# Index groups 12 to 15 of a vision tower worked out in earlier ticks of the VectorE program

## What was changed

Other ticks for four of the sixteen index groups.

Groups 4 to 11 keep their ticks. Group 12 is started in tick 19 instead of 21, group 13 in 20 instead of 23, group 14 in 22 instead of 25, group 15 in 24 instead of 27; each is wrapped one tick later. Nothing else changes.

```diff
 TICKS = 2 * NI
-STEP_TICKS = (1, 4, 8, 9, 12, 13, 17, 18, 21, 23, 25, 27)
+STEP_TICKS = (1, 4, 8, 9, 12, 13, 17, 18, 19, 20, 22, 24)
```

## The computation

```python
# second stage: sine and cosine from a table of 1024 entries, 64 neurons a token
theta = x[..., None, :] / (1.0 + jnp.abs(W)) + B_param
idx = jnp.mod(jnp.round(theta * (1024 / (2 * pi))), 1024).astype(jnp.int32)
cos_sum = jnp.sum(cos_t[idx] * attn_cos, axis=-1)
sin_sum = jnp.sum(sin_t[idx] * attn_sin, axis=-1)
out = silu(cos_sum @ proj_cos_w.T + sin_sum @ proj_sin_w.T)
...
# fourth stage ("the last attention"): 8 heads of 16
scores = jnp.einsum('bqhd,bkhd->bhqk', q, k) / jnp.sqrt(16.0)
attn = jax.nn.softmax(scores, axis=-1)
```

## The kernel as it stood

| | |
|---|---|
| time, median of 3 runs | 2935.71 us (2932.0 to 2938.29) |
| the profiled execution | time 2933.7 us, span 2932.0 us, mean granted clock 0.807 |
| TensorE busy | 2150.3 us (73%) |
| VectorE busy | 2097.7 us (72%) |
| ScalarE busy | 1680.4 us (57%) |
| GpSimd busy | 703.2 us (24%) |
| chain that ended last | PE 38%, DVE 24%, issue 13%, ACT 12%, POOL 7% |

### Its profile

How to read it: one execution, slowest core, us unless ns; L and a number is a source line. 1 busy time by engine, 2 the same in 40 slices (tenths; PEclk the granted TensorE clock), 3 DMA queues, 4 the chain that set the end, 5 groups by cost and what they waited for, 6 DMA issues and landing times.

```text
span 2932.0 us, 55603 instructions
## 1 busy us (share of the span) xinstructions
PE 2150.3 (73%) x20869; PEld 1417.9 (48%) x20869; DVE 2097.7 (72%) x4261; ACT 1680.4 (57%) x1526; POOL 703.2 (24%) x547
## 2 busy tenths in 40 slices
PE   3577776777777776777677777767777868677678
PEld 2434453545454454545354545444454535256467
DVE  2588878786878687886878787878788686733233
ACT  0275767565747566666656575756566666633233
POOL 1113221222313041313122221313041211113044
PEclk6687879796878788887879787888788785868589
DMA  7613030302122130303030212112030000047455
GB/s 93 71 13 49 7 46 7 49 10 38 21 30 30 13 46 13 46 13 45 3 50 10 38 21 37 22 21 38 13 46 1 9 1 5 6 126 170 112 144 150
DMA packets 166505, 121.86 MB, mean 42 GB/s; under 512 B 40343, under 2 KB 157015, under 8 KB 166224
## 3 DMA queue, kind: packets, MB, share of 16 engines
q1 hardware_dynamic: 127632, 91.57, 20.4%
q0 software_dynamic: 14336, 14.46, 1.9%
q10 hardware_dynamic: 24256, 12.00, 1.6%
HBM read 95.64 MB, written 23.02 MB: 40 GB/s over the span
## 4 chain that ended last, share of the span: by engine, by line
PE 38%; DVE 24%; issue 13%; ACT 12%; POOL 7%; DMA 2%; SPq 1%; ACTq 1%; DVEq 0%; POOLq 0%
DVE kbuf L846 6%; PE psum L1415 6%; ACT trig_buf L1208 6%; PE psum L1480 6%; PE psum L1589 5%; PE psum L1605 4%; POOL rstd L559 3%; DVE m L913 3%; ACT trig_buf L1275 3%; DVE bn L774 2%; DVE kbuf L854 2%; PE psum L1400 2%; DVE x_room L787 2%; PE psum L1435 1%; PE psum L1653 1%
## 5 line engine op out<-in xcount | busy, mean ns | idle before, releaser
L1208 ACT ACTIVATE trig_buf<-kbuf 128x2320 f32<-128x2320 int16 x512 | 1067.7, 2134 | 124.6 <-PE psum L1480 91.9
L1480 PE MATMUL psum<-trig_buf,trig_w 128*32 128x290 f32 x8192 | 693.4, 466 | 133.2 <-ACT trig_buf L1208 127.3
L846 DVE TENSOR_SCALAR kbuf<-x2T,lut_s,lut_b 128x580 int16<-128x580 f32 x1024 | 620.6, 667 | 6.9 <-ACT x2T L1171 6.9
L1480 PEld LDWEIGHTS psum<-trig_buf,trig_w 128*32 128x32 f32 x8192 | 238.2, 120 | 447.0 <-ACT trig_buf L1208 230.7
L856 DVE TENSOR_SCALAR kbuf<-kbuf 128x4640 int16<-128x4640 int16 x256 | 354.5, 1385 | 8.8
L1415 PE MATMUL psum<-packed_room,patch_w_room 96*128 96x143 f32 x1024 | 211.6, 384 | 89.3 <-POOL packed_room L583 81.8
L1415 PEld LDWEIGHTS psum<-packed_room,patch_w_room 96*128 96x128 f32 x1024 | 199.2, 276 | 103.8 <-POOL packed_room L583 83.3
L1275 ACT ACTIVATE trig_buf<-psum 73x1160 f32<-73x1160 f32 (+1 forms) x128 | 145.0, 1133 | 182.0 <-PE psum L1589 181.8
L556 POOL TENSOR_SCALAR ve<-mv 116x5 f32<-116x5 f32 x80 | 29.6, 370 | 857.6 <-DVE mv L779 857.4
L1589 PE MATMUL psum<-qk_room 32*73 32x145 f32 (+1 forms) x2048 | 146.9, 426 | 113.2 <-ACT trig_buf L1275 110.0
L913 DVE TENSOR_REDUCE m<-psum 73x8 f32<-73x1160 f32 (+1 forms) x128 | 173.7, 1357 | 71.1 <-PE psum L1571 71.1
(11 more groups left out here) (337 smaller groups left out, 3464.9 us busy)
## 6 DMA issues: line engine op xcount, KB each, us to landing
patch_room<-in_x_dram SPq DMA_DIRECT2D x192, 143.0 KB, 4.3
patch_room<-in_x_dram SPq DMA_DIRECT2D x192, 142.3 KB, 6.0
expert_rows<-pad_rows SPq DMA_DIRECT2D x58, 129.0 KB, 7.4
patch_room<-in_L_ffn_W_dram SPq DMA_DIRECT2D x14, 256.0 KB, 3.5
trig_w<-in_L_ffn_W_dram SPq DMA_DIRECT2D x13, 256.0 KB, 3.3
patch_room<-expert_rows SPq DMA_DIRECT2D x12, 258.0 KB, 4.6
trig_w<-expert_rows SPq DMA_DIRECT2D x11, 258.0 KB, 4.3
patch_room<-in_L_ffn_W_dram ACTq DMA_DIRECT2D x10, 256.0 KB
```

The costliest lines, as they stand in the source:

```text
L846: i = v.tensor_scalar(kbuf[:, b, 1, j], x2T[:, :], lut_s[:, n:n + 1], lut_b[:, n:n + 1], ALU.mult, ALU.add)
L1208: a.activation(trig_buf[:, g % 2, cs], kbuf[:, g % KB, cs], ACT.Sin, bias=MINUS_PI, scale=FROM_LUT).then_inc(t_act, 1)
L1480: i = mm(acc_ps[32 * j:32 * j + 32, half, 0:HALF], trig_w[:, at:at + 32], trig_buf[:, g % 2, cs, j, HALF * half:HALF * half + HALF], start ...
```

## On the chip

Run time went up by 0.64%.

| | before | after |
|---|---|---|
| median | 2938.29 us (2932.0 to 2940.59, 5 runs) | 2954.66 us (2952.29 to 2963.63, 5 runs) |
| ratio after to before | | 1.0064, 95% interval 1.0041 to 1.0087 |
| span of the profiled execution | 2932.0 us | 2952.9 us |
| mean granted clock | 0.807 | 0.789 |
| busy: TensorE, VectorE, ScalarE | 2150.3, 2097.7, 1680.4 us | 2194.3, 2103.9, 1681.4 us |

The changed kernel is slower by 0.64%; of 2938 us that is 18.8 us, with 12.0 to 25.6 us by the interval. ScalarE and VectorE are busy for as long as before. TensorE is busy for 44 us more with the same 20869 matmuls, so more of their time fell into its lower clock.

A forecast was written before the change was run, and what follows sets the result against it. VectorE was taken to bound the kernel where the change acts. 15 chunks x 0.85 us gave 13 us more, less 2 to 3 us for the chunk without front work, about +11 us: 2946.5 us, range 2934 to 2962.

The forecast's parts named there:

- The first maximum starts some 3.5 us later and loses its wait: Before the first maximum on VectorE: group 13 and half of 14 run ahead, ending near 1276.1, so its 2.55 us wait goes.
- Four waits of 1.07 us at the end: Last four maxima have no index work between them; each waits 1.07 us for TensorE, adding 3.2 us a chunk.
- 0.7 us a chunk, 0.96 by walking through the spacings: Net loss a chunk around the maxima: 3.2 us of added waits less 2.55; 0.96 us by single spacings.
- The chunk without front work gives 2 to 3 us back: In the chunk without front work a longer wait should be there to fill, giving some 2 to 3 us back.
- The earlier sines buy nothing: The sines come earlier, but the softmax's scores (L1589) wait for the last maximum, so no time is gained.
- The rival, that the change fills all of the 71.1 us idle before the maxima: All idle before the maxima filled but four waits a chunk (64 us): 2929 us; faster was given 0.11.
- The worse case, that the clock falls in the new 3.5 us gap and lengthens the rounds: TensorE drops to its lower clock in the gap before the first maximum, lengthening the rounds; no size or own chance given.
- 15 x 0.85 us, less 2 to 3: Sum over 15 chunks where both kinds of work meet, 13 us more, less the chunk without front work: about +11 us.

## Looking back

### Why the prediction was right in its direction and its mechanism, and short in its size

**The main cause, stated outright:** eight times a chunk VectorE takes the maxima of a block of scores (L913), and TensorE can make the next block only then. With groups 14 and 15 mostly ahead of the maxima, nothing is left for VectorE to do between the last four of the eight maxima, and each waits 1.07 us for TensorE's transpose and next scores. Before, one did. That adds 3 x 1.07 us a chunk and takes away a single wait of 2.55 us. In the profiles the last maximum came 0.97 us later in a usual chunk, counted from the chunk's beginning on VectorE (L870), and over the 15 chunks concerned this way grew by 10.7 us (in three kernels with the old order it repeats to 2.5 us), of the 18.8 us (12.0 to 25.6) that the kernel lost. The other 8 us have no shown cause. With the moves of groups 14 and 15 undone that way was 2.4 us shorter than before, and the loss of 0.64% went to 0.12%, which isn't clear of zero. With only half a group moved ahead, into the 2.55 us wait, the kernel became faster: 2910.9 against 2938.7 us.

Point by point:

- **The first maximum starts some 3.5 us later and loses its wait.** Right: 77.12 us behind the chunk's L870, 73.61 before.
- **Four waits of 1.07 us at the end.** Right; the timeline shows exactly four.
- **0.7 us a chunk, 0.96 by walking through the spacings.** The walk was right (0.97). The plain sum of waits was too small. A group costs 4.03 us between maxima and 4.17 us outside them, so moving work out of the maxima also makes it dearer, by 0.2 us for a group and a half; and a maximum takes 1.28 us to the next start with work behind it, 1.36 with a wait. Walk through starts, not through sums of waits.
- **The chunk without front work gives 2 to 3 us back.** Right: its way to the last maximum went from 73.04 + 22.26 to 73.31 + 19.90 us, 2.1 us less. The forecast counted this chunk beside 15 others, though it is one of the 15: 14 x 0.85 less 2 to 3 is 9 to 10 us and not 11. That its 11 us met the 10.7 us of the profiles so closely is luck, as the 0.85 was too small by 0.12 and the count too large by one.
- **The earlier sines buy nothing.** Right: ScalarE's idle time before the sines fell from 124.6 to 45.9 us and the kernel got slower.
- **The rival, that the change fills all of the 71.1 us idle before the maxima.** It fell: that idle time is 77.1 us now.
- **The worse case, that the clock falls in the new 3.5 us gap and lengthens the rounds.** Half right. The clock did fall, behind 3.69 us of idle TensorE, and L1480 took 2.16 us instead of 1.19. It lengthened none of the rounds between the maxima, as half a group of VectorE's work stood in front of each of those maxima. With the gap filled by useless matmuls the low clock in the maxima was gone (71 to 0 us over 15 chunks), the maxima of a usual chunk took as long (19.63 us), and the kernel was no faster (0.88% over the one before, against 0.64% with the gap open).
- **The step that failed: 15 x 0.85 us, less 2 to 3, as the whole sum.** It put the part from the last maximum to the next chunk at nothing, without a reason, and the whole came out 8 us higher than the way to the last maximum accounts for. In the profiles that part took 928.0 us instead of 912.6 over 15 chunks, with 590 us of low clock instead of 552. The 15.4 us between these two sums are likely too many, as the profiled execution of the kernel before took 5 us less than its median.

Where the us behind the last maximum go in one chunk can be read from TensorE's timeline. First before, with the last maximum at 1294.75 us, then after, with it at 1305.61, that is 10.86 us later:

```profile
1330.08 2.39 PE L1693 MATMUL psum<-ident,attn_room 128*116 128x128 f32 x10 [0.53 <-ACT attn_room L1266]
1332.26 2.50 PE L1415 MATMUL psum<-packed_room,patch_w_room 96*128 96x143 f32 x16
...
1340.49 1.19 PE L1480 MATMUL psum<-trig_buf,trig_w 128*32 128x290 f32 x16 [2.16 <-issue]
```

```profile
1340.86 2.39 PE L1693 MATMUL psum<-ident,attn_room 128*116 128x128 f32 x10 [0.53 <-ACT attn_room L1266]
1343.04 3.67 PE L1415 MATMUL psum<-packed_room,patch_w_room 96*128 96x143 f32 x16
...
1352.41 1.61 PE L1480 MATMUL psum<-trig_buf,trig_w 128*32 128x290 f32 x16 [2.13 <-ACT trig_buf L1208]
```

Up to L1693 both chunks run alike, to 0.1 us. Then the clock comes back later in the changed kernel, and one batch of the embedding's matmuls takes 3.67 instead of 2.50 us: over a us of the 1.71 in a single row.

What stands beside the order of the work isn't one-sided. Next to what the way to the last maximum accounts for, the measured times were 8 us higher for the change, 6 higher with only groups 12 and 13 moved, 14 higher with TensorE's gap filled, and 18 lower with half a group ahead. A plain delay of 1.12 us a chunk before the softmax, in the old order, cost its full 17.7 us; one of 0.64 us cost 0.3 us where 10.2 were due.

Some of this goes with the clock. Nineteen executions of the unchanged kernel went from 2930.0 us at a mean granted clock of 0.809 to 2956.1 us at 0.800, about 1.7 us for each 0.001. With half a group ahead the mean was 0.812 against 0.804, and with the delay of 0.64 us 0.810 against 0.803: by that slope some 13 us each (an estimate), of the 18 and the 10 us that were missing. For the change itself the same working finds nothing: its five executions had a mean of 0.793, but the 71 us of low clock that cost the maxima nothing make 0.012 of that, and the rest is 0.805, no lower than the 0.804 of the unchanged kernel in thirteen later executions. A likely reading, not shown, is that a clock which rises and falls at moments of its own meets each kernel's chunks at other places. The Trainium skill (TensorE: Matmul & The Clock Gate, section "What's actually happening") says that the monitor behind the clock runs freely and doesn't start anew with the kernel; the traces agree in so far as the low stretches lie differently from chunk to chunk of one kernel (30 to 45 us of low clock behind the maxima of the changed one). How much of this change's 18.8 us is clock stays open. What is left beside the 10.7 us is a remainder of 8 us, 1 to 15 by the interval, and no run here forces the clock while it keeps the order.

### What to carry to other kernels

Where two engines hand one buffer back and forth, count the gaps that the filler work fills, and not only the amount of work: half a group of 2 us filled a gap of 1.07 us, so work was best spread one piece a gap. Take ahead only what fits into the wait that is there: 2 us into a wait of 2.55 us gained, 6 us into it lost. And where the granted clock of a kernel differs from execution to execution, a forecast from the timeline for a change of 1 us a chunk can be off by as much again either way; make the range that wide. Before a difference between two profiles is read as a cost, look where each of the two executions lies among all runs of its kernel.

### What the runs showed of the hardware that was not expected

- A fall of the clock can be free. L1480 at 2.16 instead of 1.19 us, 71 us of low clock over 15 chunks, moved no maximum; the kernel without it was at 1.0088 of the one before, not below the 1.0064 of the kernel with it.
- The cost of a delay on the chain wasn't in proportion to it: 1.12 us a chunk cost 0.60%, 0.64 us cost 0.01%, and the mean granted clocks were 0.806 and 0.810, against 0.803 without a delay.
- One unchanged program spread over 26 us, 2930.0 to 2956.1 us in nineteen executions, at granted clocks of 0.809 in the fastest and 0.800 in the slowest.
- Sixteen calls of 128x32 by 128x128 (32 matmuls in the profile, 3.66 us) that used a quarter of the output partitions kept the granted clock at 1.00 through a gap in which it fell otherwise.
